# Expert layer by sorted jobs with indirect gathers and scatters, in place of every expert on every token

**Trace summary.** How to read it: one execution, slowest core, us unless ns; L and a number is a source line. 1 busy time by engine, 2 the same in 40 slices (tenths; PEclk the granted TensorE clock), 3 DMA queues, 4 the chain that set the end, 5 groups by cost and what they waited for, 6 DMA issues and landing times.

```text
span 614.8 us, 11456 instructions
## 1 busy us (share of the span) xinstructions
PE 459.8 (75%) x3329; PEld 400.4 (65%) x3329; DVE 463.9 (75%) x2293; ACT 310.8 (51%) x744; POOL 159.9 (26%) x158
## 2 busy tenths in 40 slices
PE   4489998992318565574846449999988769999997
PEld 3377786892217454463735448778876569999996
DVE  4962355659999999999999652457649867888886
ACT  3133325755274766657373681045544435656653
POOL 0100000010204121230403120074309424554553
PEclk9887779966556675757565565699979989999999
DMA  8400000000000000000000003000000000000000
GB/s 277 168 1 2 0 1 1 1 2 1 1 1 2 2 1 0 0 0 0 0 0 2 1 0 138 1 1 0 0 1 1 2 0 1 1 0 0 0 2 36
DMA packets 4784, 9.91 MB, mean 16 GB/s; under 512 B 2036, under 2 KB 3060, under 8 KB 4364
## 3 DMA queue, kind: packets, MB, share of 16 engines
q1 hardware_dynamic: 4748, 9.46, 4.4%
HBM read 8.93 MB, written 0.53 MB: 15 GB/s over the span
## 4 chain that ended last, share of the span: by engine, by line
PE 47%; DVE 41%; ACT 6%; issue 4%; DMA 0%; DVEq 0%; POOL 0%; SPq 0%; ACTq 0%
PE PS L1282 16%; PE PS L362 6%; DVE arena L1524 4%; DVE pk_iu L1538 4%; DVE pk_iu L1523 4%; DVE pk_raw L1531 3%; DVE arena L1564 2%; PE PS L1203 2%; DVE pk_raw L1515 2%; PE PS L1082 2%; PE PS L1189 2%; ACT arena L726 2%; PE PS L958 2%; DVE pk_cc L1588 2%; DVE arena L1573 2%
## 5 line engine op out<-in xcount | busy, mean ns | idle before, releaser
L1082 PE MATMUL PS<-arena 128*128 128x48 bf16 x520 | 54.0, 283 | 66.4 <-ACT arena L730 66.4
L1082 PEld LDWEIGHTS PS<-arena 128*128 128x128 bf16 x520 | 52.5, 150 | 69.6 <-issue 69.6
L573 POOL TENSOR_TENSOR mhl<-arena,mhh 128x520 fp32r<-128x520 f32 x32 | 54.3, 1696 | 56.3 <-DVE mhh L338 56.3
L1096 PE MATMUL PS<-wg,in_up 128*128 128x128 f32 (+1 forms) x192 | 46.3, 412 | 9.8 <-POOL wg L499 9.8
L878 ACT ACTIVATE arena<-PS,in_cols 128x260 f32<-128x260 f32 x128 | 51.0, 479 | 4.0 <-PE PS L1282 0.5
L1096 PEld LDWEIGHTS PS<-wg,in_up 128*128 128x128 f32 x192 | 40.8, 246 | 16.0 <-POOL wg L499 13.4
L726 ACT ACTIVATE arena<-eb,in_cols 128x256 bf16<-128x256 bf16 (+1 forms) x112 | 45.9, 497 | 2.4 <-DVE eb L1556 2.4
L362 PE MATMUL PS<-inv,in_back 128*128 128x65 f32 (+1 forms) x288 | 39.9, 298 | 7.1 <-DVE inv L414 3.7
L362 PEld LDWEIGHTS PS<-inv,in_back 128*128 128x128 f32 x288 | 37.2, 210 | 9.6 <-DVE inv L414 4.7
L338 DVE CAST mhh<-arena 128x520 fp32r<-128x520 f32 x64 | 28.2, 445 | 16.8 <-ACT arena L878 15.6
L1282 PE MATMUL PS<-xh,w1h 128*128 (+1 forms) x128 | 40.1, 313 | 0.0
(11 more groups left out here) (269 smaller groups left out, 1276.1 us busy)
## 6 DMA issues: line engine op xcount, KB each, us to landing
in_mw<-in_mw_dram SPq DMA_DIRECT2D x1, 2048.0 KB
arena<-in_mw_dram SPq DMA_DIRECT2D x1, 2048.0 KB, 7.6
arena<-in_pat_dram SPq DMA_DIRECT2D x1, 1024.0 KB, 5.9
out_dram<-h SPq DMA_DIRECT2D x1, 520.0 KB, 2.7
arena<-in_tokw_dram SPq DMA_DIRECT2D x1, 512.0 KB, 3.9
in_w<-in_w_dram SPq DMA_DIRECT2D x2, 256.0 KB, 3.4
in_uvw<-in_uvw_dram SPq DMA_DIRECT2D x1, 320.0 KB
in_qkv<-in_qkv_dram SPq DMA_DIRECT2D x1, 320.0 KB, 3.6
```

The costliest lines, as they stand in the source:

```text
L573: pool.tensor_tensor(mhl[:, e % 2, 2:4, :], mhid[:, e % 2, 2:4, :], mhh[:, e % 2, 2:4, :], ALU.subtract) \
L1082: last = pe.matmul(B[:, 4 + g // (n // 4), at:at + 48], bt(n)[:, k, :, :, g].rearrange("p j b -> p (j b)"), aw(n)[:, :, :, k, :].rearrange ...
L1096: last = pe.matmul(B[:, bank, 0:QUAD * n], L["up"][:, a, :], wg[:, :, 0:n, a, q], start=(a == 0 and q == 0), stop=(a == EA - 1 and q == PA ...
```

**Old kernel.**

| what | value |
|---|---|
| median of three runs | 611.97 us |
| profiled execution | 616.62 us |
| its span | 614.8 us |
| granted TensorE clock, mean of the span | 0.786 of full speed |
| TensorE busy | 459.8 us (75%) |
| VectorE busy | 463.9 us (75%) |
| ScalarE busy | 310.8 us (51%) |
| GpSimd busy | 159.9 us (26%) |
| TensorE on the chain that ended last | 47% of the span |
| the expert products' line (L1282) on that chain | 16% of the span |

**Task.**

```python
def _L1_ffn_ref(x, Wr, br, W1, b1, W2, b2):
    H = 512
    O = 128
    E = 8
    TOP_K = 1
    b, s, d = x.shape
    xf = x.reshape(-1, d)
    router_logits = xf @ Wr + br
    topk_logits, topk_idx = jax.lax.top_k(router_logits, TOP_K)
    topk_gates = jax.nn.softmax(topk_logits, axis=1)
    out = jnp.zeros((xf.shape[0], O), dtype=x.dtype)
    for k in range(TOP_K):
        idx_k = topk_idx[:, k]
        gate_k = topk_gates[:, k:k + 1]
        for e in range(E):
            h = jax.nn.relu(xf @ W1[e] + b1[e])
            oe = h @ W2[e] + b2[e]
            mask = (idx_k == e)[:, None]
            out = out + jnp.where(mask, gate_k * oe, 0.0)
    return out.reshape(b, s, O)
...
h = h + _L1_ffn_ref(_layernorm(h, axis=-1), L1_ffn_Wr, L1_ffn_br, L1_ffn_W1, L1_ffn_b1, L1_ffn_W2, L1_ffn_b2)
```

**Change tried.** Tokens are sorted by expert into 16 jobs of 128 slots, each of one expert; slots without a token stay empty. Small products with triangular and all-one matrices count and rank the tokens, and give for each job and slot the token's number (`jfrom`, `jto`) and gate (`jgate`). Both the normalized tokens and the residual are transposed to rows of 2 x 128 floats and stored to a scratch tensor in DRAM. For each job GpSimd gathers 128 rows with an indirect DMA; TensorE transposes them and does four up and four down products in plain float32; VectorE copies the weights of the job's expert, found by a number loaded into a register, to a ring of three buffers, adds the bias, multiplies by the gate and adds the residual. GpSimd scatters the rows to the output with another indirect DMA. The splits into high and low parts are gone, and the output in DRAM is tokens by features.

```diff
+JOB = 128
+JOBS = (T + 8 * (JOB - 1)) // JOB
+RING = 3
+SORTS = 4
...
-            sp.dma_start(y, h[:, :]).then_inc(sem("out_stored"), 16)
-            sp.wait_ge(sem("out_stored"), 16)
+            full = 8 * ROUTE
+            def in_rows(at):
+                return at.rearrange("(n t) f -> t n f", t=ROUTE)
+            sp.wait_ge(sem("rows_out"), 2)
+            sp.dma_start(in_rows(scratch[0:full, P:]), tokens[:, 0:8, P:]).then_inc(sem("rows_stored"), 16)
+            sp.wait_ge(sem("rows_out"), 5)
+            sp.dma_start(in_rows(scratch[0:full, 0:P]), tokens[:, 0:8, 0:P]).then_inc(sem("rows_stored"), 16)
+            sp.dma_start(in_rows(scratch[full:T, :]), tokens[:, 8:NR, :]).then_inc(sem("rows_stored"), 16)
+            sp.wait_ge(sem("out_stored"), 16 * JOBS)
...
-            for k in range(4):
-                at = slice(2 * k, 2 * k + 2)
-                pool.wait_ge(sem("moe_high"), 2 * k + 1)
-                pool.tensor_tensor(w1l[:, at], L["mw1"][:, at], w1h[:, at], ALU.subtract) \
-                    .then_inc(sem("moe_low"), 1)
-                pool.wait_ge(sem("moe_high"), 2 * k + 2)
-                pool.tensor_tensor(w2l[:, at], L["mw2"][:, at], w2h[:, at], ALU.subtract) \
-                    .then_inc(sem("moe_low"), 1)
-            for c in range(4):
-                pool.wait_ge(sem("moe_high"), c + 9)
-                pool.tensor_tensor(quarter(xl, c), quarter(x2, c), quarter(xh, c), ALU.subtract) \
-                    .then_inc(sem("moe_low"), 1)
-            with pool.Fori(0, 4) as c:
-                for e in range(EXPERTS):
-                    pool.wait_ge(sem("moe_split"), (c * 8 + e) * 3 + 2)
-                    pool.tensor_tensor(mhl[:, e % 2, 2:4, :], mhid[:, e % 2, 2:4, :], mhh[:, e % 2, 2:4, :], ALU.subtract) \
-                        .then_inc(sem("moe_hl_pool"), 1)
+            loaded(pool, "sortb")
...
+            def gather(j):
+                pool.indirect_dma_start(rows[:, j, :], None, scratch,
+                                        bass.IndirectOffsetOnAxis(ap=jfrom[:, j:j + 1], axis=0),
+                                        bounds_check=T - 1, oob_is_err=False).then_inc(sem(f"gathered{j % SORTS}"), 16)
+            def scatter(j):
+                pool.wait_ge(sem("job_out"), j + 1)
+                pool.indirect_dma_start(y, bass.IndirectOffsetOnAxis(ap=jto[:, j:j + 1], axis=0), outs[:, j, :], None,
+                                        bounds_check=T - 1, oob_is_err=False).then_inc(sem("out_stored"), 16)
+            pool.wait_ge(sem("rows_stored"), 48)
+            pool.wait_ge(sem("moe_route"), 32)
+            for j in range(SORTS):
+                gather(j)
+            pool.wait_ge(sem("moe_route"), 36)
+            for j in range(JOBS):
+                scatter(j)
+                if j + SORTS < JOBS:
+                    gather(j + SORTS)
...
+            def job_tokens(j):
+                act.wait_ge(sem("job_turned"), j + 1)
+                act.activation(xjob[:, j % 2, :], B[:, 2 + j % 2, 0:JOB], ACT.Copy).then_inc(sem("job_x"), 1)
+            def job_hidden(j):
+                if j >= 2:
+                    act.wait_ge(sem("job_down"), j - 1)
+                act.wait_ge(sem("job_up"), j + 1)
+                for k in range(4):
+                    at = EXPERTS * P + k
+                    act.activation(hjob[:, j % 2, k, :], B[:, j % 2, k * JOB:(k + 1) * JOB], ACT.Relu,
+                                   bias=wjob[:, j % RING, at:at + 1]).then_inc(sem("job_hid"), 1)
+            job_tokens(0)
+            job_tokens(1)
+            act.wait_ge(sem("moe_sums"), 5)
+            act.activation(jgate[:, :], B[0:JOB, 5, 0:JOBS], ACT.Copy).then_inc(sem("moe_gexp"), 1)
+            for j in range(JOBS):
+                job_hidden(j)
+                if j + 2 < JOBS:
+                    job_tokens(j + 2)
...
+            pe.wait_ge(sem("ln_out"), 4 * LN_MOE + 4)
+            for t in range(8):
+                last = token_rows(h, t, t // 4 * 2, t % 4 * P)
+            last.then_inc(sem("rows_turned"), 1)
             loaded(pe, "wr")
             pe.wait_ge(sem("ln_done"), 4 * LN_MOE + 4)
             for t in range(NR):
                 last = pe.matmul(B[0:ROUTE, 4, t * EXPERTS:(t + 1) * EXPERTS], x2[:, t * ROUTE:(t + 1) * ROUTE],
                                  L["wr"][:, :], start=True, stop=True)
...
+            pe.wait_ge(sem("moe_route"), 6)
+            for t in range(NR):
+                last = pe.matmul(B[0:ROUTE, 7, 0:EXPERTS], every, lmask[:, t, :],
+                                 start=(t == 0), stop=(t == NR - 1))
+            last.then_inc(sem("moe_sums"), 1)
+            for t in range(NR):
+                last = pe.matmul(B[0:ROUTE, 5, t * EXPERTS:NR * EXPERTS], every if t else before,
+                                 lmask[:, 0:NR - t, :].rearrange("p n e -> p (n e)"), start=(t == 0), stop=(t == NR - 1))
...
+            for t in range(NR):
+                pe.wait_ge(sem("moe_route"), 21 + t)
+                last = pe.matmul(B[0:JOB, 7, 0:3 * JOBS], lanes[:, t, :], picks[:, t, 0:3, :].rearrange("p v j -> p (v j)"),
+                                 start=(t == 0), stop=(t == NR - 1))
+            last.then_inc(sem("moe_sums"), 1)
+            pe.wait_ge(sem("moe_gate"), 8)
+            for t in range(NR):
+                for v in range(PARTS):
+                    last = pe.matmul(B[0:JOB, 5, 0:JOBS], lanes[:, t, :], picks[:, t, 3 + v, :],
+                                     start=(t == 0 and v == 0), stop=(t == NR - 1 and v == PARTS - 1))
+            last.then_inc(sem("moe_sums"), 1)
...
+            def job_turn(j):
+                pe.wait_ge(sem(f"gathered{j % SORTS}"), 16 * (j // SORTS + 1))
+                pe.transpose(B[:, 2 + j % 2, 0:JOB], rows[:, j, 0:P], L["ident"][:, :]).then_inc(sem("job_turned"), 1)
+            def job_up(j):
+                pe.wait_ge(sem("job_x"), j + 1)
+                pe.wait_ge(sem("job_w"), j + 1)
                 for k in range(4):
+                    last = pe.matmul(B[:, j % 2, k * JOB:(k + 1) * JOB], wjob[:, j % RING, k * P:(k + 1) * P],
+                                     xjob[:, j % 2, :], start=True, stop=True)
+                last.then_inc(sem("job_up"), 1)
+            def job_down(j):
+                if j >= 2:
+                    pe.wait_ge(sem("job_tmp"), j - 1)
+                elif j == 1:
+                    pe.wait_ge(sem("moe_route"), 36)
+                for k in range(4):
+                    pe.wait_ge(sem("job_hid"), 4 * j + k + 1)
+                    last = pe.matmul(B[0:JOB, 6 + j % 2, 0:P], hjob[:, j % 2, k, :],
+                                     wjob[:, j % RING, (4 + k) * P:(5 + k) * P], start=(k == 0), stop=(k == 3))
+                last.then_inc(sem("job_down"), 1)
+            job_turn(0)
+            job_turn(1)
+            job_up(0)
+            for j in range(JOBS):
+                if j + 2 < JOBS:
+                    job_turn(j + 2)
+                if j + 1 < JOBS:
+                    job_up(j + 1)
+                job_down(j)
...
-            loaded(dve, "mw1")
-            loaded(dve, "mw2")
-            for k in range(4):
-                at = slice(2 * k, 2 * k + 2)
-                high_part(dve, w1h[:, at], L["mw1"][:, at]).then_inc(sem("moe_high"), 1)
-                high_part(dve, w2h[:, at], L["mw2"][:, at]).then_inc(sem("moe_high"), 1)
...
+            dve.wait_ge(sem("moe_sums"), 2)
+            dve.tensor_scalar(mfull[:, :], B[0:ROUTE, 7, 0:EXPERTS], (JOB - 1) / 2, 1.0 / JOB, ALU.add, ALU.mult) \
+               .then_inc(sem("moe_route"), 1)
...
+            digits = [ROUTE, NR, 2, JOBS]
+            dve.tensor_tensor(picks[:, :, 0:2, :], picks[:, :, 2, :].unsqueeze(2).to_broadcast(digits),
+                              number.unsqueeze(3).to_broadcast(digits), ALU.mult).then_inc(sem("moe_route"), 1)
+            dve.wait_ge(sem("moe_route"), 19)
+            for t in range(NR):
+                dve.tensor_scalar(lanes[:, t, :], lane, mlane[:, t:t + 1], None, ALU.is_equal).then_inc(sem("moe_route"), 1)
+            dve.wait_ge(sem("moe_sums"), 4)
+            dve.tensor_copy(jlow[:, :], B[0:JOB, 7, JOBS:2 * JOBS]).then_inc(sem("moe_route"), 1)
+            dve.wait_ge(sem("moe_route"), 31)
+            dve.tensor_tensor(jfrom[:, :], B[0:JOB, 7, 0:JOBS], jlow[:, :], ALU.add).then_inc(sem("moe_route"), 1)
+            loaded(dve, "mw1")
+            loaded(dve, "mw2")
+            def job_weights(j):
+                e = dve.value_load(jexpert[0:1, j:j + 1], min_val=0, max_val=EXPERTS - 1)
+                dve.tensor_copy(wjob[:, j % RING, 0:4 * P], L["mw1"][:, bass.ds(e, 1), :].rearrange("p e n -> p (e n)"))
+                dve.tensor_copy(wjob[:, j % RING, 4 * P:], L["mw2"][:, bass.ds(e, 1), :].rearrange("p e n -> p (e n)")) \
+                   .then_inc(sem("job_w"), 1)
+            dve.wait_ge(sem("moe_route"), 14)
+            dve.tensor_copy(jexpert[:, :], jcount[:, :]).then_inc(sem("moe_route"), 1)
```

(209 more changed lines are left out.)

84 lines of the change are left out of this document (18 added, 66 removed).

**After the run.** Run time went down by 3.6%.

The changed kernel took 591.5 us (median of four runs, 585.49 to 594.61) against 612.09 us before (the median of four runs by then). The ratio is 0.9642, 95% interval 0.9591 to 0.9693. So it is faster by 3.6%, about 21 us, where 52 us were forecast.

The account below looks back on a forecast made before the run. TensorE's split expert products were taken to bound the kernel before. Span 515 - 1.5 + 15 x 2.7 + 4 = 558 us, against 614.8; from 612 us this gives 555, plus 5: 560 us, range 540 to 590 us.

Parts of the forecast that it names:

- the tail: After the last job: the last scatter costs about the 3.5 us of the store before, 4 us in the sum.
- 15 x 2.7 = 40.5 us: Expert loop: a job takes about 2.7 us, and 15 jobs follow the first one.
- GpSimd's price of 1.3 us for an indirect transfer: Expert loop: one gather and one scatter for each job, assumed 1.3 us each, as no row shows their cost.
- the 6 us at which the forecast would have turned to slower: Expert loop: slower if gather and scatter together hold GpSimd over 6 us; at 7 us a job, about 625 us.
- Products at 2.2 us a job: Expert loop, TensorE: nine plain float32 products of 128 columns for a job, estimated 0.25 us each, 2.2 us.
- 5 us in all, outside its sum: Whole kernel: 5 us added to 555 us for a lower TensorE clock and GpSimd's contention with VectorE.
- the two weight copies of a job: Expert loop, VectorE: copying 1,156 columns of weights for a job takes about 1.0 us.
- The sort and the first job: Serial part after the logits near 498 us: sort about 10 us, gather and first job 7 us, ending near 515 us.
- Ahead of the experts: Second feed-forward half: 17.8 us of weight splits leave VectorE but give only 1.5 us; it ends 477.8 us, residual 479.4 us.

**Why the prediction was wrong.**

The direction was right and the size was not: 560 us was forecast, in a range of 540 to 590 us, and 591.5 us were measured. The terms of its sum are compared here with the profile, whose span was to be 558 us and was 590.0. Of the 32 us between them 26 lie between the first and the last job's rows, 5 ahead of the first job's rows (518.55 us instead of 513.5) and 1 in the tail.

**The main cause: a job every 4.4 us, not every 2.7.** This is the step that failed. The forecast took the slowest engine's work for one job as the pace, 2.2 us for TensorE, about 2 for VectorE and 2.6 assumed for GpSimd, and set 15 x 2.7 = 40.5 us between the first and the last job's rows. They lay 66.3 us apart (518.55 to 584.87 us), 26 of the 32 us that the sum lacked. The engines' loads for a job were about right. The rows for a job were asked for only after the job four before it was finished, and TensorE's program held up a job until the rows of the job two after it were there. That closes a chain of 10.2 us, and two jobs pass in it. The scatter of a job waited for the scatter two jobs back, a gather until its rows landed, a transpose, four up and four down products and two steps of VectorE. The length of the chain did not follow any engine's total work: no engine was busy for more than 58% of the loop, and with three gathers ahead instead of four a turn also took 10.2 us and passed one job. With six gathers ahead instead of four, one constant, the same kernel took 557.55 us; with three it took 654.15 in one run, slower than before the change; with TensorE's transpose moved behind the down products it took 571.75. All that the forecast needed stood in the diff: the loop `scatter(j)`, `gather(j + SORTS)`, and `job_turn(j + 2)` ahead of `job_down(j)`. The forecast took four gathers issued ahead as enough and did not count how many of them the order of TensorE's program left.

**GpSimd's price of 1.3 us for an indirect transfer was right.** It was an assumption. Measured are 1.0 to 1.3 us, and 0.3 us before the next, so 2.7 to 2.9 us for a pair, far from the 6 us at which the forecast would have turned to slower. This pace is seen only with six gathers ahead, where the jobs' rows lay 36.4 us apart over 15 jobs (515.15 to 551.55 us), 2.4 us each, since only ten of the sixteen gathers stand between the scatters. The forecast of 560 us is thus close to this kernel with the chain opened, not to the kernel that was measured, and in part by luck: with six gathers the first rows came at 515.15 us instead of 513.5 and the other jobs took 36.4 us instead of 40.5.

**Products at 2.2 us a job.** The term holds at the full clock: 1.06 us of busy time for the up products and the same for the down products, each at a pace of 0.9 us, and 0.27 us for the transpose. After an idle time it does not. The first job of a turn and the second, in TensorE's timeline of the changed kernel:

```profile
523.91 0.46 PE L1403 MATMUL PS<-in_ident,arena 128*128 128x128 f32 x1 [4.26 <-DMA arena<-scratch_dram,jfrom]
524.17 1.92 PE L1410 MATMUL PS<-arena 128*128 128x128 f32 x8
525.87 1.78 PE L1422 MATMUL PS<-arena 128*128 128x128 f32 x8
527.49 0.27 PE L1403 MATMUL PS<-in_ident,arena 128*128 128x128 f32 x1
527.60 1.06 PE L1410 MATMUL PS<-arena 128*128 128x128 f32 x8
528.49 1.06 PE L1422 MATMUL PS<-arena 128*128 128x128 f32 x8
```

Behind 4.26 us of idle time eight instructions take 1.92 us, and 1.06 us later. The granted clock is 0.51 from 523.90 to 527.40 us and 1.00 from 527.50 to 529.60 us: the lower of the two clock levels, 1.2 GHz, and then 2.4. That is 0.8 us for the up and 0.7 us for the down products of each 10.2 us turn, about a seventh of it and about 9 us over six turns. The Trainium skill, in "TensorE: Matmul & The Clock Gate", Part 1, says that the default state is throttled and that activity releases the throttle; by that rule the idle waits make the loop longer once more, and the trace agrees. The forecast had 5 us in all, outside its sum, for the clock and for GpSimd's contention with VectorE. Of contention little is seen: the two weight copies of a job took 0.43 and 0.49 us in the median, 0.9 us where 1.0 was forecast. The clock is a consequence here: it rose from 0.83 to 1.00 when the chain opened, with no product changed.

**The sort and the first job.** Forecast were 10 us from the logits to the first gather and 7 us from there to the first rows. Measured were 12.9 (494.54 to 507.40) and 11.2 (507.40 to 518.55), 7 us too little together. In the sort VectorE stood still for 3.0 us for the exponential of the gates (L929), which ScalarE took up only behind the evictions of the token rows, and behind a table load of 1.28 us:

```profile
499.83 0.60 ACT L925 ACTIVATE arena<-PS 104x512 f32<-104x512 f32 x1 [0.26 <-PE PS L1353]
500.45 1.28 ACT L929 ACT_TABLE_LOAD   x1
...
501.74 0.21 ACT L929 ACTIVATE ge<-gd 104x10 f32<-104x10 f32 x1
501.99 0.22 DVE L1941 RECIPROCAL gr<-ge 104x10 f32<-104x10 f32 x1 [2.98 <-ACT ge L929]
502.12 0.11 DVE L1943 TENSOR_SCALAR mjobx<-mslot 104x10 f32<-104x10 f32 x1
```

The slots (L1943) don't need the gate; the reciprocal ahead of them in VectorE's program does. Ahead of the down products of job 0, TensorE does the transposes of jobs 0, 1 and 2 and the up products of jobs 0 and 1, at a clock of 0.57. Both are read from the trace and not tested by a run, so it stays open how much of the 3.0 us would come back without that wait.

**Ahead of the experts.** The splits that left VectorE took 17.8 us, and the forecast said that they give 1.5 us, as TensorE's second half of the feed-forward block ends just before them. On the chain, the way from the centring ahead of the feed-forward block (453.40 us before, 450.62 after) to the centring behind it (480.16 and 475.01 us) went from 26.8 us to 24.4, so 2.4 us were gained; 1.6 us of them were missing again later, as the next layer norm's centring took 3.66 us instead of 2.02, at a granted clock of 0.58. That is not shown to come from the change: with three or six gathers ahead the same centring took 2.02 us, and with five 3.66. The forecast's reasoning held: 17.8 us of work left VectorE, and the gain was only the 2.4 us down to the next chain, TensorE's. The logits still ended 2.0 us earlier than forecast, for the run was 2.8 us ahead at 450 us, before anything in the change acts.

**The tail.** The last scatter ends the kernel 5.1 us after the last rows, against 4 forecast.

**What to carry to other kernels.**

A loop over several engines has two limits: the busiest engine's work for one item, and the length of the whole chain divided by the items that may be on their way at once. Count the second from the order of each engine's own program, because a wait on a later item that stands ahead of an earlier one's work takes away look-ahead: here the transpose of the job two later left two of four gathers, and moved behind the down products it left three. When all engines in a loop idle for much of it, change the distance by one in both directions before making any of them faster.

**What the runs showed of the hardware.**

The record of a gather on GpSimd is much shorter than the transfer. In the changed kernel it was 1.03 us in the median, while its rows landed 3.2 us after its start (2.8 to 4.2, sixteen gathers of 128 rows of 1 KB). The Trainium skill, in "Perfetto Trace Analysis", section "DMA Instruction — SWDGE (GPSIMD)", says that the profile's end of such an instruction is the end of the descriptor generation and not of the data; the trace agrees, and whoever counts only GpSimd's 1.03 us misses 2.2 us of the chain.

The Trainium skill, in "DMA: Bandwidth & Descriptors", section "Anatomy of one DMA — SWDGE (gpsimd) path", gives a fixed part of about 2.0 us and bytes over 436 GB/s; for these 128 KB that makes an estimate of 2.3 us. The median measured here is 3.2 us from the start of the instruction on, and the measurement decides.

Issuing six gathers ahead instead of four, with every product unchanged, raised TensorE's granted clock in the loop from 0.83 to 1.00. The chain of waits cost twice, once in waiting and once in slower products after each wait.
